# A third pair of gate and up banks in the expert stage, four experts' gates loaded beside the gather, and a later rounding of the last rows

**Profiler page.** How to read it: one execution, slowest core, us unless ns; L and a number is a source line. 1 busy time by engine, 2 the same in 40 slices (tenths; PEclk the granted TensorE clock), 3 DMA queues, 4 the chain that set the end, 5 groups by cost and what they waited for, 6 DMA issues and landing times. The chain is left out here.

```text
span 1283.6 us, 36685 instructions
## 1 busy us (share of the span) xinstructions
PE 1197.3 (93%) x12618; PEld 950.1 (74%) x12618; DVE 910.4 (71%) x2918; ACT 830.3 (65%) x2312; POOL 821.2 (64%) x906
## 2 busy tenths in 40 slices
PE   5999999997999997999999999999999998898997
PEld 3666666665877776787877878787878886686786
DVE  3788888877676764777787777777787765377656
ACT  3899889997655544666676656566766665446444
POOL 4666566656823642878988778878888785342441
PEclk9999999998999997999999999999999999899998
DMA  8000000000024310000000000000000000022202
GB/s 161 15 1 1 0 1 1 0 1 2 1 91 133 92 37 1 2 2 2 1 0 1 0 1 0 1 0 0 1 0 1 0 1 1 1 69 89 84 27 67
DMA packets 34370, 28.54 MB, mean 22 GB/s; under 512 B 4011, under 2 KB 30412, under 8 KB 34252
## 3 DMA queue, kind: packets, MB, share of 16 engines
q1 hardware_dynamic: 31916, 25.61, 7.2%
q10 hardware_dynamic: 2336, 1.57, 0.7%
HBM read 24.65 MB, written 2.52 MB: 21 GB/s over the span
## 5 line engine op out<-in xcount | busy, mean ns | idle before, releaser
L1864 ACT ACTIVATE b_arena<-b_S,b_shift 128x256 f32<-128x256 f32 x512 | 237.5, 483 | 198.9 <-DVE b_shift L1928 196.6
L1670 POOL TENSOR_TENSOR b_arena<-b_arena,b_r_sum 128x512 f32<-128x512 f32 x256 | 260.9, 1041 | 97.8 <-DVE b_r_sum L1935 97.4
L1928 DVE TENSOR_REDUCE b_shift<-b_S 128x2 f32<-128x512 f32 x256 | 158.8, 681 | 53.2 <-PE b_S L1759 53.1
L236 POOL TENSOR_TENSOR a_prob<-a_prob,a_shift 128x256 f32<-128x256 f32 (+1 forms) x128 | 103.2, 828 | 114.2 <-DVE a_shift L522 114.2
L1768 PE MATMUL b_K<-identity,b_arena 128*128 128x128 f32 x1024 | 134.2, 277 | 8.4 <-ACT b_v L1851 4.6
L1768 PEld LDWEIGHTS b_K<-identity,b_arena 128*128 128x128 f32 x1024 | 111.4, 140 | 23.4 <-issue 14.0
L318 PE MATMUL a_K<-identity,a_prob 128*128 128x128 f32 x768 | 120.0, 281 | 8.4 <-DVE a_o L534 7.9
L1783 PE MATMUL b_K<-b_arena,b_v 128*64 128x256 f32 x1024 | 124.6, 385 | 1.8 <-DVE b_arena L1940 1.8
L1864 ACT ACTIVATION_READ_ACCUMULATOR b_arena<-b_S,b_shift 128x1 f32 x512 | 109.0, 213 | 0.0
L522 DVE CUSTOM_DVE_ANT_0 a_prob<-a_S,a_bias 128x256 f32<-128x256 f32 x256 | 107.4, 420 | 0.0
L1783 PEld LDWEIGHTS b_K<-b_arena,b_v 128*64 128x64 f32 x1024 | 68.2, 136 | 50.1 <-issue 20.6
(11 more groups left out here) (285 smaller groups left out, 3342.1 us busy)
## 6 DMA issues: line engine op xcount, KB each, us to landing
normed<-f_l_rows SPq DMA_DIRECT2D x16, 256.0 KB, 5.1
f_w_w_in<-wg SPq DMA_DIRECT2D x32, 128.0 KB, 2.5
f_w_w_in<-wu SPq DMA_DIRECT2D x32, 128.0 KB, 2.7
f_w_w_down<-wd SPq DMA_DIRECT2D x32, 128.0 KB, 3.0
out<-tokens SPq DMA_DIRECT2D x3, 512.0 KB, 3.2
a_bias<-a_bias_by_distance SPq DMA_DIRECT2D x16, 64.0 KB, 4.0
a_bias<-a_bias_by_distance ACTq DMA_DIRECT2D x16, 64.0 KB, 6.4
b_w_out<-b_wqk SPq DMA_DIRECT2D x2, 256.0 KB, 5.4
```

What stands on the lines that cost most here:

```text
L236: last = nc.gpsimd.tensor_tensor(two, two, shift[:, GH * (g % 2):GH * (g % 2) + 2, t:t + 1].broadcast_to([128, 2, cols.stop - cols.start]) ...
L1670: nc.gpsimd.tensor_tensor(prob[at][:, :, :], prob[at][:, :, :], r, ALU.mult).then_inc(s["scaled"], 1)
L1864: last = nc.scalar.activation(prob[at][:, t, :], S[i][:, N * t:N * t + N], ACT.Exp, bias=shift[:, at, t:t + 1], accum_out=total[:, at, t:t ...
L1928: nc.vector.tensor_reduce(shift[:, at, :], S[i][:, :].rearrange("p (t k) -> p t k", t=NH), AX.X, ALU.max, negate=True).then_inc(s["mx"], 1)
```

**Old kernel.**

| | before |
|---|---|
| median of three runs | 1283.26 us |
| the profiled execution, and its span | 1285.37 us, 1283.6 us |
| TensorE busy | 1197.3 us (93%) |
| VectorE busy | 910.4 us (71%) |
| ScalarE busy | 830.3 us (65%) |
| GpSimd busy | 821.2 us (64%) |
| one L1436 product (128x256), median and longest | 283 and 562 ns |
| the second block's `experts`: first gate product, first `add_rows`, last add to the tokens | 1174.60, 1245.33 and 1277.87 us onward |

**Task.**

```python
logits = jnp.einsum('bsd,ed->bse', hidden_states, gate_w)
scores = jax.nn.softmax(logits, axis=-1).transpose(0, 2, 1)
topk_w, topk_idx = jax.lax.top_k(scores, cap)          # each of 16 experts takes its best 32 tokens
x_tok = jnp.take_along_axis(hidden_states[:, None, :, :], topk_idx[..., None], axis=2)
g = jnp.einsum('becd,efd->becf', x_tok, Wg)
u = jnp.einsum('becd,efd->becf', x_tok, Wu)
h = jax.nn.gelu(g, approximate=False) * u
eo = jnp.einsum('becf,edf->becd', h, Wd) * topk_w[..., None]
flat = flat.at[flat_idx].add(eo.reshape(-1, d))        # added back to the tokens
...
shared = jnp.einsum('bsf,df->bsd', jax.nn.gelu(gs, approximate=False) * us, Ws_d)
return out + shared
```

**Modification.** G and U get three banks each, taken in turn, in place of two each; the two banks P are gone, and their part in the sums goes to the third G and U. TensorE's wait ahead of each gate product is now for the product of three pairs earlier, and there is a wait ahead of the first `add_rows`. The gates of four experts are loaded in `gather`, where it was two. VectorE makes the 16 0/1 matrices of the first four sequences from step 4 on, where it was from step 0, and the last three behind the loop. ScalarE's last rounding, `eo_high(LAST + 3)`, stands behind the copies of sequences 4 and 5 and the mix of 8 and 9, where it stood ahead of them. The last four sequences are stored by two and two, where each had a transfer of its own.

```diff
--- before.py
+++ after.py
@@ -1194,8 +1194,9 @@
     blk = ctx.enter_context(nc.Block())
     @blk.sync
     def _(sp):
+        for e in range(weights.SETS):
+            weights.load_gates(sp, e, e)
         for e in range(weights.EARLY):
-            weights.load_gates(sp, e, e)
             weights.load_down(sp, e, e)
 
     @blk.gpsimd
@@ -1250,8 +1251,10 @@
     act_g, hid = part(0), [part(1), part(2), part(3)] + [sb(f"hid{n}", [128, FT, S]) for n in range(3, RING)]
     eo = [sb(f"eo{u}", [128, FOUR, D]) for u in range(2)]
     turned = [act_g[:, u, 0:N] for u in range(2)]
-    G, U, Y, P = ([bank(n + str(t)) for t in range(2)] for n in ("G", "U", "Y", "P"))
-    A, B = [P[0], P[1], G[0], U[0]], [G[1], U[1]]
+    SETS_GU = 3
+    G, U = ([bank(n + str(t)) for t in range(SETS_GU)] for n in ("G", "U"))
+    Y = [bank(f"Y{t}") for t in range(2)]
+    A, B = [G[2], U[2], G[0], U[0]], [G[1], U[1]]
     if early:
         early.beside_experts(ctx)
         early.staging(ctx)
@@ -1266,7 +1269,7 @@
     @blk.sync
     def _(sp):
         for e in range(E):
-            if e + 2 < E:
+            if SETS <= e + 2 < E:
                 need(sp, weights.s["w_lo"], e - 1)
                 weights.load_gates(sp, e + 2, (e + 2) % SETS)
             if e >= weights.EARLY:
@@ -1279,7 +1282,7 @@
         if early:
             early.load(sp)
         if out is not None:
-            batches = [FOUR * (q + 1) for q in range(PARTS - 1)] + list(range(FOUR * (PARTS - 1) + 1, NB + 1))
+            batches = [FOUR * (q + 1) for q in range(PARTS - 1)] + [NB - 2, NB]
             for first, last in zip([0] + batches, batches):
                 sp.wait_ge(s["xadd"], last)
                 sp.dma_start(out.rearrange("b (t p) d -> p (b t) d", p=128)[:, NH * first:NH * last, :],
@@ -1310,7 +1313,7 @@
                 for t in range(FT):
                     act.wait_ge(s["gu"], FT * e + t + 1)
                     need(act, s["hid"], FT * (e - 1) + t + 1)
-                    nc.scalar.activation(act_g[:, t, :], G[t][:, :], ACT.Gelu).then_inc(s["gel"], 1)
+                    nc.scalar.activation(act_g[:, t, :], G[(FT * e + t) % SETS_GU][:, :], ACT.Gelu).then_inc(s["gel"], 1)
             if n >= 0:
                 eo_high(n)
             if early and 5 <= step < 9:
@@ -1328,7 +1331,7 @@
             copy_sum(b + 1)
             if b + 4 < NB:
                 mix(b + 4)
-            if b == 2:
+            if b == 4:
                 eo_high(LAST + 3)
         if early:
             early.load_exp(act)
@@ -1383,11 +1386,13 @@
                 for t in range(FT):
                     dve.wait_ge(s["gel"], FT * e + t + 1)
                     need(dve, s["y"], PARTS * (e // FOUR - 1))
-                    nc.vector.tensor_tensor(hid[e % RING][:, t, :], act_g[:, t, :], U[t][:, :], ALU.mult).then_inc(s["hid"], 1)
+                    nc.vector.tensor_tensor(hid[e % RING][:, t, :], act_g[:, t, :], U[(FT * e + t) % SETS_GU][:, :], ALU.mult).then_inc(s["hid"], 1)
             if n >= 0:
                 scale(n)
-            if step < NK * mixes.BATCHES:
-                mixes.by_vector(step // NK, step % NK)
+            if step >= FOUR:
+                mixes.by_vector((step - FOUR) // NK, (step - FOUR) % NK)
+        for n in range(E + 1 - FOUR, NK * mixes.BATCHES):
+            mixes.by_vector(n // NK, n % NK)
         scale(LAST)
         scale(LAST + 1)
         mix(4)
@@ -1452,8 +1457,9 @@
             hi = xg_hi[:, step, :, :].rearrange("p b c -> p (b c)")
             lo = xg_lo[:, step, :, :].rearrange("p b c -> p (b c)")
             for t in range(FT):
-                need(pe, s["hid"], FT * (step - 1) + t + 1)
-                for k, bank_ in enumerate((G[t], U[t])):
+                n = FT * step + t
+                need(pe, s["hid"], n - SETS_GU + 1)
+                for k, bank_ in enumerate((G[n % SETS_GU], U[n % SETS_GU])):
                     cols = slice(128 * t, 128 * t + 128)
                     nc.tensor.matmul(bank_[:, :], w_hi[step % 2][:, k, cols], hi, start=True, stop=False)
                     nc.tensor.matmul(bank_[:, :], w_hi[step % 2][:, k, cols], lo, start=False, stop=False)
@@ -1462,6 +1468,7 @@
             if step >= FOUR:
                 down(step - FOUR)
         most, rest = range(NK - 1), range(NK - 1, NK)
+        pe.wait_ge(s["hid"], FT * E - 2)
         add_rows(0, most)
         add_rows(1, most)
         down(LAST)
```

**Effect.** The edit saved 0.69% of the run time.

The changed kernel takes 1274.47 us (median of five, 1272.73 to 1274.79) against 1283.26 before: a ratio of 0.9931 with a 95% interval of 0.9916 to 0.9946. The forecast was 1275.

A forecast was written before the change was run, and what follows sets the result against it. The prediction took TensorE to bound the expert stage. Per block, 2.5 (stall), 1.6 (dip) and 0.4 us (first experts), counted twice, made 9.0 us, less about 0.8 for new small waits: 1275 us, range 1271 to 1280.

The forecast's parts named there:

- The stall: Behind the last expert of each block: TensorE's sums of sequence 8, and all behind, would start 2.5 us earlier.
- new small waits: Anywhere in the changed kernel: about 0.8 us in all of the 9.0 us gain would be given back.
- The dip of the clock: Behind the stall in each block: slower products cost an estimated 1.6 us, most of which would go with the idle time.
- The grant of 0.84 over the last 22 us: At the kernel's end: mean granted clock, read as the clock having fallen behind the stall, with products at 0.41 us.
- The first experts: First steps of each block's experts: third pair of banks and later 0/1 matrices would give back only about 0.4 us.
- The merged store: Kernel's end: storing two sequences at once would be about even.

**Why the prediction was right, and where its terms were not.**

The main cause of the gain is the place of one instruction in ScalarE's list. Behind the last expert of each of the two expert blocks, TensorE adds the experts' rows back to the tokens by products with 0/1 matrices, sequence by sequence. Ahead of the change, the last rounding of the experts' rows on ScalarE waited 3.39 us for VectorE there and held back copies and 0/1 matrices that could have been made meanwhile, so that TensorE stood idle for 0.79 and then 1.32 us. With that rounding moved alone, and nothing else changed, the kernel took 1277.9 us against 1283.88, 6.0 of the 8.8 us of the whole change. With everything but that move it took 1280.61 against 1283.88, a gain of 3.3. The rest of the gain comes from the first four experts of each block, 1.44 and 1.67 us by the traces, mainly through the third pair of gate and up banks.

- **The stall: the mechanism was right, the size a little high.** The forecast was that the sums of sequence 8 start 2.5 us earlier in each block and all behind them as well. They do start 2.62 us earlier in the second block (17.63 us behind the first row product, where it was 20.25), but part is given back to VectorE, which now bounds the rest: the chain of waits runs through its adds and 0/1 matrices for 7.5 us. Where the clock held in both, the adding of rows took 30.8 to 30.9 us with the stall and 28.91 and 28.51 us without: 1.9 and 2.4 us. That is 4.3 us for 5.0. The prediction had set 0.8 us aside in all for new small waits, which is about this difference.
- **The dip of the clock: right in size, wrong in how often.** The fall of TensorE's granted clock behind the stall was put at 1.6 us in each block. Such a dip takes the grant of the stretch from 1.00 to 0.95; products start every 0.21 us in place of 0.12, the lower of the two levels (1.2 GHz in place of 2.4), for about 3.4 us. The grant of 0.84 over the last 22 us, by which the prediction saw the dip, is not the dip alone: it takes in the end of the span, where TensorE has nothing left to do and the grant falls as well. It is 0.57 from 1266 to 1270 us, in the dip, and 0.54 from 1280 to 1282, with no product on TensorE. The dip cost about 1.5 us: with the stall, the second block's stretch took 32.38 to 32.42 us with a dip and 30.87 to 30.91 without. But it did not follow each stall: it came in 4 of 8 stretches of adding rows (four profiles of two blocks) where TensorE had stood idle, and the one profile of before had it in both blocks. On an average of half, it is worth about 1.5 us to the kernel, not 3.2; that is an estimate from these few profiles. It came in 0 of 8 such stretches where TensorE had not been idle, 4 of them with the stall kept and filled by products that nobody reads. That speaks for the idle time as a condition, but 8 of each are few, and what decides between dip and no dip in the same kernel stays open. The Trainium skill (Perfetto Trace Analysis, Matmul Optimizations) says that it is important that matmuls run back-to-back in batches, since the engine scales its power with use; these traces agree, with 0.95 in half of the stretches behind idle time and 1.00 in all the others.
- **The first experts: the step that failed.** The prediction took one wait of 0.31 us that the trace listed (there is a second, of 0.25 us, ahead of the fifth expert), gave the third pair and the later matrices 0.4 us a block, and said that the earlier gate loads touched nothing that was waited for. The first four experts went from 12.66 and 12.82 us to 11.22 and 11.15: 1.44 and 1.67, about 0.4 us for each expert. The listed waits leave out most of it. In the second block, the last product of one expert and the first of the next started 0.51, 0.70, 0.53 and 0.65 us apart, where products otherwise start every 0.23 us; in the changed kernel it is 0.22 to 0.24 each time. That is 1.47 of the 1.67 us. With the third pair alone the second block had its whole gain (11.15 us), and the first only a quarter (12.29), since ScalarE still waited 0.56 us for gates and TensorE 0.33 and 0.51 for their low parts. With four experts' gates loaded early as well, it took 11.24. So the third pair is worth 1.67 us where the weights are there, the early gates on top of it 1.05 us in the first block alone, and the later 0/1 matrices nothing that can be seen. That the early gates touched nothing waited for held with two pairs; with three, TensorE runs into the late gates in the first block. The Trainium skill (Perfetto Trace Analysis, Matmuls) advises to rotate independent groups through different banks, so that emptying one overlaps with the next group. The second block agrees, with 1.67 us for a third pair; for the twelve experts behind, with the down products in between, two pairs were enough (57.91 us both times).
- **The merged store: about even was nearly right.** The end behind the last turning back grew from 5.85 to 6.13 us. Of the other profiles, the one with the merged store has 6.12, and those with single stores have 5.78 to 5.95 and once 7.38. The last transfer is 256 KB and lands in 2.6 us (median), where those of 128 KB took 1.9.

By the experiments the sum is 1.9 + 2.4 for the stalls, 1.44 + 1.67 for the first experts, about 1.5 for the dips and -0.3 for the store: 8.6 us, against 8.8 measured (6.9 to 10.8 by the interval). That they agree within 0.2 us is more than the sum can claim, as dips of the clock elsewhere in the kernel move single executions by as much as the parts: in the gathers of the two blocks, where TensorE is idle for 2.57 us, the profile of before had one in both and that of the changed kernel in neither. The prediction came to nearly the same 8.2 us by counting the stall and the dips 1.6 us too high (2 x 4.1 less the 0.8 set aside is 7.4, for 5.8), the store 0.3 too high (0 for -0.3) and the first experts 2.3 too low (0.8 for 3.1): misses that cancel. The closeness of the total is luck in this part.

**What to carry to other kernels.**

Where an engine works through its list in order, an instruction whose input comes late belongs behind the work that is ready: look for a long idle time on an engine that is not the bottleneck, and see what stands behind it in its list. Count the cost of double buffering from the distance between equal instructions of successive rounds, not from the listed waits, as these leave small gaps out. A dip of the clock seen in one profile is not a cost of each execution; other profiles of the same stretch tell how often it comes.

**What was not expected of the hardware.**

A stop of TensorE of only 0.79 and 1.32 us, with 0.7 us of work in between, can be followed by about 3.4 us at half clock, and as often is not: 4 of 8. Idle times of 2.57 us ahead of the gathers were followed by such a fall in 10 of 16 cases, those of 1.44 to 1.94 us ahead of the first expert in 1 of 16. Products 0.21 us apart also showed behind the stage boundaries, for example from 493.89 us on in the changed kernel, behind an idle time of 4.20 us. And halving the number of the last stores made the end longer by 0.28 us, where the last transfer is twice as large; the Trainium skill (Perfetto Trace Analysis, DMA Optimizations) says that splitting may let parts start sooner and end the whole sooner where the DMA engines are otherwise idle, which fits.
